# A pipelined cross-attention kernel: the turned x split one period sooner, another order on three engines, lead built up in steps

## Chip, cores and metric

The kernel runs on one core of a Trainium2 chip. The metric is the device time in microseconds of one execution, the median of several.

## What is computed

There are 64 batches. Each has x (128 tokens, 256 wide) and two side inputs, context and fside (128 tokens, 128 wide). x attends to each side input on its own, and both results are added to x. A normed dense layer closes with a residual:

```python
def _cma(x1, x2, ...):            # once with ctx, once with fside
    x1n = _ln(x1, ln1_g, ln1_b)
    x2n = _ln(x2, ln2_g, ln2_b)
    q, k, v = x1n @ Wq + bq, x2n @ Wk + bk, x2n @ Wv + bv
    attn = softmax(einsum('bqe,bke->bqk', q, k) * scale)
    return einsum('bqk,bke->bqe', attn, v) @ Wo + bo
output = out_a + out_v + text
residual = output
output = _ln(output, ln_g, ln_b) @ fc_W + fc_b
return output + residual
```

## The kernel before

Two batches make a pair, so there are 32 pairs. In a setup phase the weights are folded: q and k weights into one matrix m, v and output weights into o, the last norm's gain into f. Each of these is kept as a high and a low part in a reduced-precision format (F32R), and so are the activations that meet them: high times high, high times low and low times high are added up in PSUM. High parts are made by ScalarE (a copy), low parts by a subtraction on VectorE or GpSimd.

The main loop runs over periods t. Each engine has its own program, `period(t)`, and executes it strictly in order; semaphores tie them together. In period t an engine works on several pairs at once:

- SyncE issues all DMAs: `read_blocks(t+1)`, `write_blocks(t+2)`, the loads of a later pair, `store(t-4)`.
- GpSimd: `norm_scalars` (L362, the scale and offset of a norm, a chain of four small instructions, the second a pow), `x_low(t+1)` (L410), `normalise_c(t+3)` (cn, L390), `normalise_attn(t)` (L401).
- ScalarE, when settled: `yn_high(t-3)`, `take_attnT(t-1)`, `xn_high(t+1)` (L485), `normalise_x` (xn), `ac_high(t-1)`, `exponentials(t)`, `normalise_y(t-2)` (yn), `take_uT(t+1)`.
- VectorE, when settled: `add_result(t-4)`, `yn_low(t-3)`, `find_maxima(t)`, `turn_c(t+2)`, `ac_low(t-1)` (acT_lo), the statistics of a later x and raw pair, `invert_sums(t)`, `add_y(t-1)` with the statistics of y.
- TensorE, when settled: `turn_attn(t-1)` (transposes), `scores(t)`, attention times cn for t-1 (L1045), `dense(t-3)`, `project(t-1)`, `transform(t+1)` (u = m times x), `turn_yn(t-2)`.

"Settled" is t from 4 to 29 (L239). In the other periods TensorE runs transform, project, dense, and VectorE and ScalarE have other orders too.

x and cn must be transposed. cn from pair 2 on, and x from pair 10 on (`x_turned`, L223), are transposed with the help of DMA: VectorE transposes 32x32 blocks into `turned` (`turn_c`, L693, with x(p+1) beside c(p)), SyncE writes them to a DRAM buffer `scratch` (L300) and reads them back block by block into `mixed` (L311, four DMAs). Thus block p of `mixed` holds c(p) and x(p+1). Earlier pairs of x are transposed by TensorE (L1025) and their low part is made by VectorE (L802).

How far a stage runs ahead of t is told by `ahead(t, usual, since)` (L213): the usual lead before period `since`, both pairs in that period, one more afterwards. LOADS_AHEAD 3, STATS_AHEAD 4, SCALARS_AHEAD 5 and XN_AHEAD 6 are these periods. The period of STATS_AHEAD takes the statistics of two whole pairs, and that of SCALARS_AHEAD two chains of scalars, one right after the other. `stats` has two slots, so statistics wait for the norm of the pair before last (norm_ready).

## Time and profile before

| | |
|---|---|
| times of three runs | 261.75, 262.76, 262.80 us, median 262.76 |
| time of the profiled execution | 262.73 us |
| its span | 260.9 us |
| granted TensorE clock | full in all 40 slices |
| busy: TensorE matmul, weight load | 249.9 us (96%), 241.3 us (92%) |
| busy: VectorE, ScalarE, GpSimd | 216.7 (83%), 199.7 (77%), 195.3 us (75%) |
| DMA | 54.73 MB, queues 69% busy |

The span is the time from the first to the last instruction; the 1.8 us between it and the time lie around it. In the rows PE is a matmul and PEld a weight load of TensorE, DVE is VectorE, ACT ScalarE, POOL GpSimd and SPq SyncE's queue. A row of a timeline gives the start and the length of an instruction, or of several alike that follow each other ("x4"); lengths of neighbours overlap a little where an engine is pipelined.

### The profile page before, as it was taken

How to read it: one execution, taken by the hardware profiler on the slowest of the kernel's cores; microseconds unless marked ns; L12 is line 12 of the kernel's file. 1: busy time of each engine (PE TensorE's matmuls, PEld its weight loads, DVE VectorE, ACT ScalarE, POOL GpSimd, SP SyncE). 2: the span in 40 equal slices, each digit the busy share in tenths (PEclk: the TensorE clock that was granted, in tenths of full speed). 3: DMA queues.
4: the chain of work that ended last, by engine and by line, in shares of the span. 5: the costliest groups of instructions: out<-in, count | busy, mean ns of one | idle time of the engine just before them, and what ended most of it. 6: DMA issues, size and time to landing. Idle time of an engine off the chain costs nothing.

```text
span 260.9 us, 6560 instructions
## 1 busy us (share of the span) xinstructions
PE 249.9 (96%) x2046; PEld 241.3 (92%) x2046; DVE 216.7 (83%) x415; ACT 199.7 (77%) x566; POOL 195.3 (75%) x348
## 2 busy tenths in 40 slices
PE   7799889989999999999999999999999999999994
PEld 7777879989999999999999999999999999999984
DVE  3576987898798999999999999999999997774783
ACT  2676788877878988888888888988888888867750
POOL 1598897679556888888888889888888888745240
PEclk9999999999999999999999999999999999999999
DMA  6993364967757888988888888888897755552104
GB/s 179 311 279 97 104 169 124 265 175 204 197 157 218 268 255 249 275 268 264 246 266 265 265 250 262 261 262 251 257 281 249 235 182 187 182 157 68 44 27 137
DMA packets 61573, 54.73 MB, mean 210 GB/s; under 512 B 4705, under 2 KB 58721, under 8 KB 61538
## 3 DMA queue, kind: packets, MB, share of 16 engines
q1 hardware_dynamic: 61538, 54.30, 69.2%
q8 instruction: 17, 0.28, 0.5%
q14 instruction: 18, 0.15, 0.2%
HBM read 32.26 MB, written 22.02 MB: 208 GB/s over the span
## 4 chain that ended last, share of the span: by engine, by line
PE 70%; DVE 8%; POOL 7%; issue 4%; SPq 4%; DMA 3%; ACT 3%; POOLq 0%; DVEq 0%; ACTq 0%
PE bank_s L1011 9%; PE bank_ac L1046 9%; PE bank_y L994 6%; PE bank_y L989 5%; PE bank_u L980 5%; PE bank_y L990 5%; PE bank_u L975 4%; PE bank_u L976 4%; PE bank_pT L910 4%; PE bank_f L963 4%; PE bank_f L950 4%; PE bank_f L951 4%; PE bank_cT L933 4%; DMA raw<-in_fside 2%; POOL rstd L384 2%
## 5 line engine op out<-in xcount | busy, mean ns | idle before, releaser
L397 POOL TENSOR_SCALAR cn<-raw,rstd,offset 128x128 f32<-128x128 f32 x128 | 56.5, 462 | 0.7
L384 POOL TENSOR_TENSOR rstd<-var_eps,minus_half 128x8 f32<-128x8 f32 (+2 forms) x37 | 54.2, 1465 | 2.9
L527 ACT ACTIVATE exps<-bank_s,neg_max 128x128 f32<-128x128 f32 x128 | 45.5, 383 | 1.4 <-DVE neg_max L669 1.4
L405 POOL TENSOR_TENSOR attn<-exps,inv_sum 128x512 f32<-128x512 f32 x31 | 32.3, 1043 | 18.4 <-DVE inv_sum L685 17.5
L534 ACT ACTIVATE uT<-bank_u 128x512 f32<-128x512 f32 x32 | 19.2, 599 | 32.1 <-PE bank_u L980 32.1
L514 ACT ACTIVATE xn<-x_ring,offset,rstd 128x256 f32<-128x256 f32 x64 | 34.9, 604 | 2.3 <-POOL offset L388 2.3
L541 ACT ACTIVATE yn<-y,offset,rstd 128x256 f32<-128x256 f32 x63 | 35.2, 625 | 2.0 <-POOL offset L388 2.0
L1046 PE MATMUL bank_ac<-attnT,cn 128*128 128x128 f32 x256 | 35.4, 281 | 0.4 <-ACT attnT L499 0.4
L950 PE MATMUL bank_f<-f_hi,yT_hi 128*128 128x256 f32 x120 | 33.3, 300 | 0.0
L1011 PE MATMUL bank_s<-mixed,uT 128*128 128x128 f32 x240 | 33.3, 282 | 0.0
L975 PE MATMUL bank_u<-xT_hi,m_hi 128*128 128x256 f32 x128 | 33.3, 283 | 0.0
L989 PE MATMUL bank_y<-o_hi,acT_hi 128*128 128x256 f32 x126 | 32.9, 283 | 0.2 <-ACT acT_hi L521 0.2
L976 PE MATMUL bank_u<-xT_hi,m_lo 128*128 128x256 f32 x128 | 32.7, 279 | 0.0
L990 PE MATMUL bank_y<-o_lo,acT_hi 128*128 128x256 f32 x126 | 32.5, 281 | 0.0
L1046 PEld LDWEIGHTS bank_ac<-attnT,cn 128*128 128x128 f32 x256 | 31.0, 191 | 0.6 <-ACT attnT L499 0.6
L951 PE MATMUL bank_f<-f_lo,yT_hi 128*128 128x256 f32 x120 | 31.0, 280 | 0.0
L1011 PEld LDWEIGHTS bank_s<-mixed,uT 128*128 128x128 f32 x240 | 29.1, 191 | 1.5
L674 DVE TENSOR_TENSOR yT_lo<-bank_cT,yT_hi 128x512 fp32r<-128x512 f32 x29 | 20.0, 690 | 12.5 <-ACT yT_hi L483 12.4
L413 POOL TENSOR_TENSOR xT_lo<-mixed,xT_hi 128x512 fp32r<-128x512 f32 x22 | 28.7, 1304 | 1.3 <-ACT xT_hi L490 1.3
L527 ACT ACTIVATION_READ_ACCUMULATOR exps<-bank_s,neg_max 128x1 f32 x128 | 28.7, 224 | 0.0
L377 POOL TENSOR_TENSOR var_eps<-stats,counts_eps 128x8 f32<-128x8 f32 (+2 forms) x37 | 7.5, 204 | 26.5 <-DVE stats L743 18.8
L994 PE MATMUL bank_y<-o_hi,acT_lo 128*128 128x256 f32 x126 | 26.3, 290 | 0.5 <-DVE acT_lo L679 0.5
(152 smaller groups left out, 695.3 us busy)
## 6 DMA issues: line engine op xcount, KB each, us to landing
scratch<-turned SPq DMA_DIRECT2D x22, 512.0 KB, 3.0
mixed<-scratch SPq DMA_DIRECT2D x88, 128.0 KB, 3.5
x_ring<-in_x SPq DMA_DIRECT2D x32, 256.0 KB, 3.5
out<-result SPq DMA_DIRECT2D x31, 256.0 KB, 3.4
raw<-in_ctx SPq DMA_DIRECT2D x32, 128.0 KB, 3.4
raw<-in_fside SPq DMA_DIRECT2D x32, 128.0 KB, 3.4
scratch<-turned SPq DMA_DIRECT2D x8, 256.0 KB, 2.7
mixed<-scratch SPq DMA_DIRECT2D x32, 64.0 KB, 2.5
```

The lines of the kernel that those rows point to most:

```text
L384: pool.tensor_tensor(rstd[:, r, cols], var_eps[:, w, cols], minus_half[:, cols], ALU.pow).then_inc(rstd_done, 1)
L397: last = pool.tensor_scalar(cn[:, p % CN_RING, a, b, :], raw[:, p % RAW_RING, a, b, :], rstd[:, r, i:i + 1], offset[:, r, i:i + 1], ALU.mu ...
L527: last = act.activation(exps[:, w, i, :], bank_s[:, i * P:(i + 1) * P], ACT.Exp, bias=neg_max[:, w, i:i + 1], accum_out=exp_sum[:, w, i:i ...
L950: pe.matmul(o, yT_hi[slot][:, k, b, :], f_hi[:, k, :], start=(k == 0), stop=False)
L951: pe.matmul(o, yT_hi[slot][:, k, b, :], f_lo[:, k, :], start=False, stop=False)
L975: pe.matmul(u, m_hi[:, a, k, :], xT_hi[slot][:, k, :], start=(k == 0), stop=False)
L976: pe.matmul(u, m_lo[:, a, k, :], xT_hi[slot][:, k, :], start=False, stop=False)
L989: pe.matmul(o, acT_hi[slot][:, 2 * a + b, :], o_hi[:, a, :], start=(a == 0), stop=False)
L990: pe.matmul(o, acT_hi[slot][:, 2 * a + b, :], o_lo[:, a, :], start=False, stop=False)
L994: last = pe.matmul(o, acT_lo[slot][:, 2 * a + b, :], o_hi[:, a, :], start=False, stop=(a == 1))
L1011: last = pe.matmul(bank_s[:, at:at + P], uT[:, slot, a, b, :], cT_ab, start=True, stop=True)
L1046: last = pe.matmul(bank_ac[:, i * P:(i + 1) * P], cn[:, (t - 1) % CN_RING, i // 2, i % 2, :], attnT[:, v, i, :], start=True, stop=True)
```

## The change

- TensorE: no settled order any more. Every period runs transform, project, dense, so in t = 4 to 29 transform comes in front of project and dense.
- ScalarE, settled: attnT first, then yT_hi; uT in front of yn; the high part of the turned x is made as the last step of a period, for t+2 (`x_high`), not as the third step for t+1.
- GpSimd: scalars, cn, attn, then a second chain of scalars if there is one, then `x_low(t+2)` last, where `x_low(t+1)` stood between scalars and cn.
- VectorE, settled: turn_c in front of the maxima, then yT_lo, then the turning of x (`turn_x`, split off from turn_c), then acT_lo.
- Settled begins with t=9 instead of 4. In t = 4 to 8 VectorE and ScalarE keep the order of the first periods; there turn_x follows turn_c, behind acT_lo and the statistics.
- Lead: loads take their double step at t=2, the statistics of x at t=3, those of the raw inputs at t=4, scalars at t=5, xn at t=6. `stats` has four slots, and waits accordingly.
- The X_TURNED_EVERY parameter, which was 1, is gone; counts of waits that follow from it are written out.

```diff
@@ -42,9 +42,10 @@
 TURNED_ON_PE = 2
-LOADS_AHEAD, STATS_AHEAD, SCALARS_AHEAD, XN_AHEAD = 3, 4, 5, 6
-X_TURNED_FROM, X_TURNED_EVERY = 10, 1
-SETTLED = 4
+LOADS_AHEAD, X_STATS_AHEAD, RAW_STATS_AHEAD, SCALARS_AHEAD, XN_AHEAD = 2, 3, 4, 5, 6
+STATS_RING = 4
+X_TURNED_FROM = 10
+SETTLED = X_TURNED_FROM - 1
 
@@ -126,7 +127,7 @@
         y = sb("y", [P, RING, 2, DT])
-        stats = sb("stats", [P, 2, 4, 2, 3])
+        stats = sb("stats", [P, STATS_RING, 4, 2, 3])
         last_bn = sb("last_bn", [P, 2, 6])
@@ -222,11 +223,7 @@
 
-            return X_TURNED_FROM <= p < PAIRS and (p - X_TURNED_FROM) % X_TURNED_EVERY == 0
-
-        def turns_of_x(p):
-
-            return sum(not x_turned(q) for q in range(p + 1))
+            return X_TURNED_FROM <= p < PAIRS
 
@@ -366,8 +363,8 @@
                     pool.wait_ge(in_bn_done, k + 1)
-                squares = stats[:, w].rearrange("p i b s -> p (i b) s")[:, cols, 2]
-                mean = stats[:, w].rearrange("p i b s -> p (i b) s")[:, cols, 1]
+                squares = stats[:, k % STATS_RING].rearrange("p i b s -> p (i b) s")[:, cols, 2]
+                mean = stats[:, k % STATS_RING].rearrange("p i b s -> p (i b) s")[:, cols, 1]
                 add = counts_eps[:, cols]
@@ -414,22 +411,27 @@
 
+            def scalars(k, t):
+                y_pair = t - 2 if is_pair(t - 2) and k == y_chain(t - 2) else None
+                first, after = (0 if is_pair(k) else 6), (6 if y_pair is None else 8)
+                if first < after:
+                    norm_scalars(k, first, after, y_pair)
+
             def period(t):
+                chains = ahead(t, 3, SCALARS_AHEAD)
                 if t == 0:
                     normalise_attn(t)
-                for k in ahead(t, 3, SCALARS_AHEAD):
-                    y_pair = t - 2 if is_pair(t - 2) and k == y_chain(t - 2) else None
-                    first, after = (0 if is_pair(k) else 6), (6 if y_pair is None else 8)
-                    if first < after:
-                        norm_scalars(k, first, after, y_pair)
+                scalars(chains[0], t)
                 if t == 1:
                     normalise_attn(t)
-                if x_turned(t + 1):
-                    x_low(t + 1)
                 if is_pair(t + 3):
...
                     normalise_attn(t)
+                for k in chains[1:]:
+                    scalars(k, t)
+                if x_turned(t + 2):
+                    x_low(t + 2)
 
@@ -482,16 +484,15 @@
 
-            def xn_high(t, v):
-                p = t + 1
+            def x_high(p):
                 wait_pairs(act, u_done, p - 1)
...
                     act.wait_ge(mixed_in[(p - 1) % 2], mixes(p - 1))
-                    act.activation(flat(xT_hi[v]).rearrange("p (m i c) -> p m i c", m=4, i=4), turned_x(p),
+                    act.activation(flat(xT_hi[p % 2]).rearrange("p (m i c) -> p m i c", m=4, i=4), turned_x(p),
                                    ACT.Copy).then_inc(xhi_ready, 1)
                 else:
-                    act.wait_ge(xT_done, turns_of_x(p))
-                    act.activation(flat(xT_hi[v]), bank_xT[:, :], ACT.Copy).then_inc(xhi_ready, 1)
+                    act.wait_ge(xT_done, p + 1)
+                    act.activation(flat(xT_hi[p % 2]), bank_xT[:, :], ACT.Copy).then_inc(xhi_ready, 1)
 
@@ -509,7 +510,7 @@
                 elif p >= 2:
-                    act.wait_ge(xT_done, turns_of_x(p - 2))
+                    act.wait_ge(xT_done, p - 1)
                 for b in range(2):
@@ -562,12 +563,14 @@
                     return
+                if settled(t):
+                    take_attnT(t, v)
                 if is_pair(t - 3):
                     yn_high(t, v)
-                if 3 <= t < PAIRS - 1:
+                if 3 <= t < PAIRS - 1 and not settled(t):
                     take_attnT(t, v)
-                if is_pair(t + 1):
-                    xn_high(t, v)
+                if is_pair(t + 1) and not x_turned(t + 1):
+                    x_high(t + 1)
                 if t == -1:
@@ -587,13 +590,14 @@
                     normalise_x(t + 2)
-                y_first = t == 2 or settled(t)
-                if y_first:
+                if t == 2:
                     normalise_y(t)
...
                     take_uT(t, v)
-                if is_pair(t - 2) and not y_first:
+                if is_pair(t - 2) and not t == 2:
                     normalise_y(t)
+                if x_turned(t + 2):
+                    x_high(t + 2)
 
@@ -695,21 +699,23 @@
                                      cn[:, p % CN_RING].rearrange("p a b (j c) -> p (a b) j c", c=32))
-                if x_turned(p + 1):
-                    dve.wait_ge(xn_ready, p + 2)
-                    last = dve.transpose(turned[:, p % 2, :, 4:8, :].rearrange("p j m c -> p m j c"),
-                                         xn[:, (p + 1) % 2].rearrange("p k b (j c) -> p (k b) j c", c=32))
-                last.then_inc(turned_ready, 1)
+                if not x_turned(p + 1):
+                    last.then_inc(turned_ready, 1)
+
+            def turn_x(p):
+                dve.wait_ge(xn_ready, p + 1)
+                dve.transpose(turned[:, (p - 1) % 2, :, 4:8, :].rearrange("p j m c -> p m j c"),
+                              xn[:, p % 2].rearrange("p k b (j c) -> p (k b) j c", c=32)).then_inc(turned_ready, 1)
 
...
                 dve.wait_ge(loaded[p % X_RING], 48 * (p // X_RING + 1))
-                wait_pairs(dve, norm_ready, p - 1)
-                dve.bn_stats(stats[:, p % 2, 0].rearrange("p b s -> p (b s)"),
+                wait_pairs(dve, norm_ready, p - STATS_RING + 1)
+                dve.bn_stats(stats[:, p % STATS_RING, 0].rearrange("p b s -> p (b s)"),
                              x_ring[:, p % X_RING].rearrange("p b d -> p d b"))
...
                 for a in range(2):
-                    last = dve.bn_stats(stats[:, p % 2, 1 + a].rearrange("p b s -> p (b s)"),
+                    last = dve.bn_stats(stats[:, p % STATS_RING, 1 + a].rearrange("p b s -> p (b s)"),
                                         raw[:, p % RAW_RING, a, :, :].rearrange("p b d -> p d b"))
@@ -739,8 +745,8 @@
                 dve.wait_ge(y_ready, p + 1)
-                wait_pairs(dve, norm_ready, y_chain(p) - 1)
-                dve.bn_stats(stats[:, y_chain(p) % 2, 3].rearrange("p b s -> p (b s)"),
+                wait_pairs(dve, norm_ready, y_chain(p) - STATS_RING + 1)
+                dve.bn_stats(stats[:, y_chain(p) % STATS_RING, 3].rearrange("p b s -> p (b s)"),
                              y[:, p % RING].rearrange("p b d -> p d b")).then_inc(y_bn_done, 1)
@@ -794,6 +800,19 @@
                     add_result(t - 4)
+                if settled(t):
+                    turn_c(t + 2)
+                    find_maxima(t, w)
+                    yn_low(t, v)
+                    if x_turned(t + 3):
+                        turn_x(t + 3)
+                    ac_low(t, v)
+                    if is_pair(t + 5):
+                        x_stats(t + 5)
+                        raw_stats(t + 5)
+                    invert_sums(t, w)
+                    add_y(t - 1)
+                    return
                 if is_pair(t - 3):
@@ -815,24 +834,18 @@
                     raw_stats(2)
-                if settled(t):
-                    turn_c(t + 2)
-                    ac_low(t, v)
-                    for p in ahead(t, 4, STATS_AHEAD):
-                        if is_pair(p):
-                            x_stats(p)
-                            raw_stats(p)
-                    invert_sums(t, w)
-                    add_y(t - 1)
-                    return
-                if t >= -1 and is_pair(t + 4):
-                    x_stats(t + 4)
+                if t >= -1:
+                    for p in filter(is_pair, ahead(t, 4, X_STATS_AHEAD)):
+                        x_stats(p)
                 if is_pair(t - 1):
                     ac_low(t, v)
-                if t >= -1 and is_pair(t + 4):
-                    raw_stats(t + 4)
+                if t >= -1:
+                    for p in filter(is_pair, ahead(t, 4, RAW_STATS_AHEAD)):
+                        raw_stats(p)
                 if TURNED_ON_PE <= t + 2 < PAIRS and t >= 1:
                     turn_c(t + 2)
+                    if x_turned(t + 3):
+                        turn_x(t + 3)
                 if is_pair(t):
@@ -1052,12 +1065,6 @@
                     pe.wait_ge(lo_made, 1)
-                if settled(t):
-                    dense(t - 3, v)
-                    project(t - 1, v)
-                    transform(t + 1, v)
-                    turn_yn(t - 2, w)
-                    return
                 if is_pair(t + 1):
...
                 if t == 1:
```

## Rows read from the trace of the kernel before

**Rows 1.** Table of stretches: start:end, length, busy us (and instructions) of PE, PEld, DVE, ACT, POOL, then clock, DMA share, GB/s.

```profile
46.00:54.00 8.00, 7.56 (x67) 7.32 (x65) 7.31 (x15) 6.36 (x18) 4.88 (x9) 1.00 0.88 243
54.00:62.00 8.00, 7.59 (x65) 7.36 (x66) 7.38 (x14) 5.94 (x18) 7.17 (x15) 1.00 0.70 197
62.00:70.00 8.00, 8.00 (x66) 7.60 (x67) 6.36 (x13) 6.74 (x19) 5.06 (x10) 1.00 0.62 176
70.00:78.00 8.00, 7.73 (x68) 7.52 (x66) 7.17 (x14) 6.12 (x19) 5.06 (x10) 1.00 0.59 174
78.00:85.50 7.50, 7.23 (x62) 7.02 (x61) 6.67 (x14) 5.62 (x18) 4.79 (x8) 1.00 0.82 234
85.50:234.20 148.70, 148.70 (x1262) 147.27 (x1261) 132.81 (x243) 123.58 (x356) 128.42 (x206) 1.00 0.80 245
```

**Rows 2.** Waits of weight loads, 46 to 90 us: total us, times, longest.

```profile
PEld bank_pT L910 <- POOL attn L405: 1.3, 2, 0.9
PEld bank_y L994 <- DVE acT_lo L679: 1.2, 3, 0.5
```

**Rows 3.** Timeline of one middle period: start us, length us, engine, line, operation.

```profile
142.14 0.47 PEld L910 LDWEIGHTS bank_pT<-ident,attn 128*128 128x128 f32 x4
...
146.45 0.19 PEld L994 LDWEIGHTS bank_y<-o_hi,acT_lo 128*128 128x128 f32 x1
...
145.75 0.65 DVE L679 TENSOR_TENSOR acT_lo<-bank_ac,acT_hi 128x512 fp32r<-128x512 f32 x1
```

**Rows 4.** Timeline of ScalarE, same period; in brackets its idle time before, and the releaser.

```profile
142.01 0.60 ACT L534 ACTIVATE uT<-bank_u 128x512 f32<-128x512 f32 x1 [1.13 <-PE bank_u L980]
...
146.81 0.64 ACT L541 ACTIVATE yn<-y,offset,rstd 128x256 f32<-128x256 f32 x1
```

**Rows 5.** SyncE's reads of mixed at 148.91, and the time of L311 to landing, 146 to 151 us.

```profile
148.91 1.80 SPq L311 DMA_DIRECT2D mixed<-scratch  x4
...
DMA to landing us min/median/max: 3.5/3.8/4.3
```

**Rows 6.** Timeline of GpSimd, same period as rows 3.

```profile
144.71 1.30 POOL L413 TENSOR_TENSOR xT_lo<-mixed,xT_hi 128x512 fp32r<-128x512 f32 x1
...
147.85 1.04 POOL L405 TENSOR_TENSOR attn<-exps,inv_sum 128x512 f32<-128x512 f32 x1
```

**Rows 7.** Costliest groups of the page: total busy us, mean ns of one, idle us before.

```profile
L397 POOL TENSOR_SCALAR cn<-raw,rstd,offset 128x128 f32<-128x128 f32 x128 | 56.5, 462 | 0.7
L384 POOL TENSOR_TENSOR rstd<-var_eps,minus_half 128x8 f32<-128x8 f32 (+2 forms) x37 | 54.2, 1465 | 2.9
```

**Rows 8.** Timeline of GpSimd and VectorE near 26 us, in the start.

```profile
25.27 2.18 POOL L397 TENSOR_SCALAR cn<-raw,rstd,offset 128x128 f32<-128x128 f32 x4
...
25.94 0.76 DVE L663 SCALAR_TENSOR_TENSOR f_lo<-f,f_hi 128x512 fp32r<-128x512 f32 x1
```

**Rows 9.** Timeline: SyncE's reads of block 4, and the weight loads of scores(4).

```profile
39.56 1.75 SPq L311 DMA_DIRECT2D mixed<-scratch  x4
...
46.85 0.75 PEld L1011 LDWEIGHTS bank_s<-mixed,uT 128*128 128x128 f32 x6
```

**Rows 10.** Timeline of t=3: acT_lo on VectorE, and the weight load that needs it.

```profile
42.32 0.67 DVE L679 TENSOR_TENSOR acT_lo<-bank_ac,acT_hi 128x512 fp32r<-128x512 f32 x1
...
43.16 0.19 PEld L994 LDWEIGHTS bank_y<-o_hi,acT_lo 128*128 128x128 f32 x1
```

**Rows 11.** Timeline of VectorE, t=4: inv_sum.

```profile
52.88 0.16 DVE L685 RECIPROCAL inv_sum<-exp_sum 128x4 f32<-128x4 f32 x1
```

**Rows 12.** Timeline: turn_attn's first loads in t=7 and t=9 (cut windows), inv_sum of t=7.

```profile
69.73 0.25 PEld L910 LDWEIGHTS bank_pT<-ident,attn 128*128 128x128 f32 x2
...
85.51 0.14 PEld L910 LDWEIGHTS bank_pT<-ident,attn 128*128 128x128 f32 x1
...
75.98 0.17 DVE L685 RECIPROCAL inv_sum<-exp_sum 128x4 f32<-128x4 f32 x1
```

**Rows 13.** Timeline of weight loads in t=30: the load of u that waited.

```profile
237.62 0.30 PEld L980 LDWEIGHTS bank_u<-xT_lo,m_hi 128*128 128x128 f32 x2 [0.45 <-POOL xT_lo L413]
```

## The prediction

> **What bounds the kernel now.** I read the table of stretches first. Two columns speak of TensorE: the matmul column and the weight-load column. From 85.5 to 234.2 us, 21 periods, weight loads fill 147.27 of 148.70 us at full clock, while VectorE, ScalarE and GpSimd have 15 to 25 us of idle time each [rows 1]. A period takes 148.7/21 = 7.08 us there and is made of TensorE's own instructions: nothing that moves work on the other engines can shorten it by more than its 1.4 us of holes. Between 46 and 85.5 us the picture differs: weight loads leave 0.68, 0.64, 0.40, 0.48 and 0.48 us open in five slices, 2.68 us together [rows 1]. So the change can win in the build-up and at the end, and can only hold or lose in the long middle.
>
> The matmul column would make the build-up's holes 0.44 + 0.41 + 0 + 0.27 + 0.27 = 1.4 us, half of that [rows 1]. The Trainium skill (Perfetto Trace Analysis, "Identifying the Most-Contended Engine") calls matmul busy time a bad measure and wants the weight-load share; the slice 62 to 70, full by the one and 0.40 us short by the other, bears it out. By the matmul column the most that the build-up could give back would be 1.4 us instead of 2.7.
>
> Then the list of waits of weight loads, 46 to 90 us, names these holes: turn_attn waits for GpSimd's attn twice (0.9 and 0.4), and the projection for acT_lo of VectorE three times (1.2), 2.5 of the 2.7 us [rows 2]; the rest is a wait for acT_hi in t=6. I number periods by t; positions are counted from the first weight load of turn_attn in that period.
>
> **The middle, part by part.** One period there begins at 142.14.
>
> TensorE: transform (u) moves in front of the projection and the dense layer. The same matmuls run, so the sum is 0. The projection stays where it was, since u and dense are equally long; dense now ends right in front of turn_yn instead of 2.9 us before it. add_result, first on VectorE in the next period, may then wait some 0.1 us; VectorE has idle time before find_maxima, so 0.
>
> acT_lo is the edge that decides. Before, VectorE starts it at 145.75 and ends at 146.40; its weight load starts at 146.45 [rows 3]. There is no slack at all. Ahead of it stood maxima, turn_c, turn_x; now stand maxima, yn_low, turn_x. The one swapped for the other is a pass over 128x512 like acT_lo itself (0.65 us [rows 3]); I take them as equal, so acT_lo does not move. If turn_x came late by d, every one of 20 periods would grow by d. It waits for xn, which ScalarE now reaches after attnT and yT_hi instead of uT, yT_hi, attnT and xT_hi; I find xn done no later than before. I take 0. The bounds are -0.07 a period (all of the 1.4 us of holes) and +0.05, that is -1.4 to +1.0 us.
>
> ScalarE: uT now waits for nothing, because u is done 2.8 us sooner. The 1.13 us that ScalarE stood idle at 142.01 for bank_u [rows 4] go, but ScalarE is not the bound: 0. Its work is 7.1 - 1.13 = 5.95 us a period. attnT, now first, can start when the transposes are through, at +0.75 (0.47 of loads [rows 3] and some 0.3 until the results stand), so the queue ends at about +6.7 to +6.85. Its last piece is x_high(t+2), 0.64 of it, from +6.2. In front of that is yn, done at +6.3 instead of +5.8 (a first half of it at 146.81, [rows 4]), since uT (0.60) is ahead of it. turn_yn, 0.45 long and right before the next turn_attn, loads at +6.65. A slack of 0.35 is left: 0. Behind x_high wait attnT of the next period, which cannot start before 7.1 + 0.75 = +7.85, and GpSimd's x_low.
>
> The queue of SyncE is not changed in the middle. The four reads of mixed for block t+1 start here at 148.91, the last some 1.4 us later, and land 3.5 to 4.3 us after issue [rows 5]: at 154.6 at the latest, which is +5.4 of the period that began at 149.24. x_high wants them at +6.2. Slack 0.8, and 1.0 more before attnT is pushed: 0. Before, the same data was wanted only a period later; the scores of t+1 still want the cn part then.
>
> GpSimd: x_low (1.30 [rows 6]) moves from in front of cn to behind attn [rows 6]. attn stays at its place, released by inv_sum: it ends at 148.89, 0.35 before turn_attn [rows 6]. x_low then waits for x_high, runs from about +6.85 to +8.15, and the next scalars (the pow of 1.46 [rows 7] and three short instructions, about 2.5) and cn (56.5/128 x 4 = 1.77 [rows 7]) end at +12.4, that is +5.3 of the next period, before attn's turn at +5.7. Slack 0.4: 0.
>
> Can the move make x_low longer? One row says that a GpSimd instruction group can be stretched: four cn took 2.18 us while VectorE ran f_lo, against those 1.77 [rows 8]. With 0.4 us added, GpSimd's slack of 0.4 is just used up, and the price is about 0. The Trainium skill (SBUF — State Buffer, "Who interferes with whom") says that VectorE and GpSimd block each other if the VectorE instruction has two inputs in SBUF; f_lo has, so the row agrees. The VectorE work that x_low now meets (the statistics of y, add_result) has at most one operand from SBUF, so by that page the 0.4 is 0. I count it as a small part of the slow rival only.
>
> **The build-up.** The double steps of lead are spread: loads at t=2, x statistics at t=3, raw statistics at t=4, scalars at t=5 behind attn, xn at t=6 as before. Until t=8 the order on VectorE and TensorE is now that of the first periods.
>
> The wider ring of statistics takes away waits for norm_ready that did not end last before, and costs nothing: 0.
>
> SyncE, t=2: load(9) brings three DMAs forward by a period, in front of the reads of block 4, which stood at 39.56 [rows 9]. Three issues take 1.7 us, so the last read goes at about 42.7 and lands by 46.2 with the 3.5 us of [rows 5]; scores(4) loads at 46.85 [rows 9]: 0.
>
> t=3: x_stats(8) goes in front of acT_lo. That one was done at 42.99 for a load at 43.16 [rows 10]; a step of 0.62 later it is late by 0.5. Loss 0.5.
>
> t=4: one x_stats less before inv_sum (-0.62), all of it 0.5 later: inv_sum at 52.75 in place of 52.88 [rows 11], so attn and turn_attn come 0.1 sooner. The loss of t=3 is swallowed in the 0.9 us that TensorE waited here. Sum -0.1.
>
> t=5: the second chain of scalars (its pow alone some 1.4 [rows 7]) is behind attn now. The 0.4 us wait goes. Sum -0.5.
>
> t=6: ScalarE still makes two xn ahead of acT_hi: its 0.4 us [rows 1] stay. yn, now behind uT, may cost 0.1: 0 taken.
>
> t=7, t=8: the two periods took 85.51 - 69.73 = 15.78, 7.89 each, 0.48 of it waiting for acT_lo behind turn_c and turn_x [rows 1, 12]. That wait goes, acT_lo is in front of them. But what these periods are really bound by is VectorE: inv_sum stands at 75.98 = +6.25 [rows 12], behind the same instructions, and attn ends 1.3 us later. The next turn_attn comes at +7.6, not at 7.89 - 0.48 = +7.4. So 0.3 each: sum -1.1. Bounds: -0.3 (nothing gained in these two, and 0.2 more lost) and -1.5 (the full 0.48 each).
>
> Transition, t=8 and 9: turn_x(10) ends late in t=7 (+6.2), so block 9 is written, read and landed about 8 us later, at t=8 +6.7, where ScalarE reaches x_high(10) at +6.45. x_high(10) ends 0.4 us before ScalarE can start the next attnT: 0, up to 0.5 if both transfers take the longest times seen.
>
> **The end.** In t=30 the weight load of u waited 0.45 us for x_low(31) [rows 13]. That is done a period sooner now. Next in line are uT, which ScalarE reaches after the exponentials at 238.8 and ends 0.1 before scores(31) wants it, and attn(30), also within 0.1. I take -0.4, from 0 to -0.45.
>
> **Sum.** -1.1 + 0 - 0.4 = -1.5 us. The profiled execution took 262.73 us with a span of 260.9; its span becomes 259.4 and its time 261.2. The median of the three runs, 262.76, is the same number within 0.03. Forecast 261.2 us, own range 260.6 to 261.8.
>
> **Rivals.** *More is won.* VectorE does not bind t=7 and t=8 and acT_lo comes a little sooner in the middle: half of the middle's holes is -0.7; -1.5 - 0.4 - 0.7 = -2.6, 260.1 us. For it: acT_lo has zero slack, so each bit gained there counts. Against: the instructions in front of it are equally long.
>
> *The gain is not made* (the change does not do what it says). The delay at t=3 is not absorbed because attn is late anyway, the transition costs 0.5, VectorE is no lighter: -0.3 - 0.4 + 0.5 = -0.2: 262.5 us. For it: VectorE does the same work in the build-up, and the gain hangs on waits of 0.1 to 0.5.
>
> *The edge shifts.* turn_x starts 0.05 later, 20 x 0.05 = 1.0: 262.2 us, no difference to be measured. For it: zero slack in [rows 3].
>
> *Slower.* The last step of ScalarE's period gets the data too late. If mixed lands after about +6.6, 1.2 us later than in [rows 5], x_high drags x_low, scalars, cn and attn beyond GpSimd's slack, and after +7.2 attnT too; each period then grows by the excess. From 0.15 us a period on, the result is slower by over 0.5%; at 0.2 us it is 20 x 0.2 = 4.0: 261.2 + 4.0 = 265.2 us. For it: ScalarE, GpSimd and the transfers now form one chain with slacks of 0.35 to 0.8. Against: every reading lands in time.
>
> **Chances.** Forecast 0.45, more 0.18, gain not made 0.17, edge 0.12, slower 0.08. A measurement of this kernel can tell about 0.5%, 1.3 us, from no change: faster means under 261.45, which holds four fifths of the forecast and all of "more": 0.54. Same: the rest of the forecast, the two middle cases and a little of slower: 0.39. Slower: 0.07. The range for 8 in 10 takes the forecast, most of "more" and both middle cases: 259.9 to 262.8.
>
> **What would show it.** Right: turn_attn of t=9 at about 84.4 in place of 85.51; a hole of 0.5 at the projection of t=3 and of about 0.3 before turn_attn at t=5; none in u at t=30; 7.05 to 7.1 us a period between. Wrong: holes in the middle in front of turn_yn, turn_attn or the load of acT_lo, ScalarE waiting for a DMA before x_high in every period, or t=7 and t=8 still at 7.9.

## The result

| | us |
|---|---|
| before, median of 4 runs | 262.66 (261.75 to 262.80) |
| changed, median of 4 runs | 259.25 (258.90 to 259.76) |
| ratio, 95% interval | 0.988 (0.9865 to 0.9895) |
| profiled execution of the changed kernel: time, span | 259.76, 258.0 |
| weight loads | 239.0 us, 93% |
| VectorE, ScalarE, GpSimd | 84%, 78%, 75% |
| later comparison of the same two kernels on another occasion | 258.98 against 262.32, ratio 0.988 (0.986 to 0.990) |

Faster by 3.4 us (1.2%), where 1.5 was forecast. The sign and most parts of the build-up and the end came out as forecast; the middle, forecast at 0, did not, and the time lies below the stated range of 259.9 to 262.8.

The table of stretches of the changed kernel, with the columns of [rows 1]; the first five stretches are t=4 to t=8, then comes t=9, then t=10 to 29 (the borders are rounded to some 0.1 us):

```profile
46.80:54.40 7.60, 7.60 (x67) 7.36 (x65) 6.90 (x14) 6.01 (x17) 5.04 (x9) 1.00 0.45 129
54.40:61.70 7.30, 7.27 (x63) 7.28 (x64) 6.69 (x14) 6.13 (x17) 5.45 (x11) 1.00 0.71 197
61.70:69.60 7.90, 7.88 (x67) 7.49 (x66) 6.68 (x13) 6.87 (x19) 6.48 (x12) 1.00 0.58 165
69.60:77.10 7.50, 7.50 (x67) 7.34 (x65) 6.80 (x13) 6.00 (x17) 5.03 (x9) 1.00 0.65 185
77.10:84.50 7.40, 7.40 (x65) 7.31 (x64) 6.96 (x14) 6.13 (x17) 5.03 (x9) 1.00 0.87 246
84.50:92.10 7.60, 7.43 (x62) 6.95 (x60) 7.20 (x14) 6.11 (x18) 6.21 (x11) 1.00 0.98 289
92.10:231.70 139.60, 139.33 (x1199) 138.98 (x1200) 125.00 (x231) 118.74 (x339) 121.47 (x198) 1.00 0.82 252
```

The last row is the surprise. The 20 middle periods take 139.6 us, 6.98 each, and 6.95 where nothing is late; before they took 7.08. Weight loads now fill 138.98 of 139.60 us.

Taken from the first weight load of turn_attn in each period, the two profiled executions compare like this (us; t=3 begins at 38.67 before and at 39.04 after, which is scatter of the start, 38.38 in another execution of the changed kernel; the last row is taken to the ends of the spans, 260.9 and 258.0):

| stretch | before | after | difference | forecast |
|---|---|---|---|---|
| t=3 | 7.31 | 7.76 | +0.45 | +0.5 |
| t=4 | 8.23 | 7.62 | -0.61 | -0.6 |
| t=5 | 7.72 | 7.28 | -0.44 | -0.4 |
| t=6 | 7.80 | 7.88 | +0.08 | 0 |
| t=7, t=8 | 15.78 | 14.98 | -0.80 | -0.6 |
| t=9 | 7.06 | 7.60 | +0.54 | 0 |
| t=10 to 29 | 141.67 | 139.58 | -2.09 | 0 |
| t=30 to the end | 26.66 | 26.26 | -0.40 | -0.4 |
| sum | | | -3.27 | -1.5 |

### The profile page after: what moved, and what is told of

It reads as the page before. It is cut to its first block, busy times and chain, and to the rows that moved or that the text cites. A ratio compares the mean times of both kernels' runs of the same rounds, so it can differ in the third digit from the quotient of the medians.

```text
span 258.0 us, 6558 instructions
## 1 busy us (share of the span) xinstructions
PE 246.3 (95%) x2046; PEld 239.0 (93%) x2046; DVE 215.9 (84%) x415; ACT 200.5 (78%) x566; POOL 194.4 (75%) x348
## 4 chain that ended last, share of the span: by engine, by line
PE 63%; POOL 12%; DVE 8%; issue 7%; SPq 4%; DMA 3%; ACT 1%; POOLq 0%; DVEq 0%; ACTq 0%
PE bank_ac L1059 8%; PE bank_s L1024 8%; PE bank_y L1007 5%; PE bank_pT L923 4%; PE bank_y L1002 4%; PE bank_y L1003 4%; PE bank_u L993 4%; PE bank_u L988 4%; PE bank_u L989 4%; PE bank_f L964 4%; POOL rstd L381 4%; PE bank_f L976 4%; PE bank_f L963 4%; PE bank_cT L946 4%; POOL cn L394 3%
## 5 line engine op out<-in xcount | busy, mean ns | idle before, releaser
L988 PE MATMUL bank_u<-xT_hi,m_hi 128*128 128x256 f32 x128 | 35.9, 303 | 0.1
L410 POOL TENSOR_TENSOR xT_lo<-mixed,xT_hi 128x512 fp32r<-128x512 f32 x22 | 28.0, 1273 | 8.4 <-ACT xT_hi L491 7.6
L500 ACT ACTIVATE attnT<-bank_pT 128x512 f32<-128x512 f32 x32 | 19.1, 596 | 19.0 <-PE bank_pT L923 18.8
L1024 PE MATMUL bank_s<-mixed,uT 128*128 128x128 f32 x240 | 31.7, 275 | 0.0
L673 DVE TENSOR_REDUCE neg_max<-bank_s 128x4 f32<-128x512 f32 x32 | 22.0, 689 | 10.8 <-PE bank_s L1024 10.8
L963 PE MATMUL bank_f<-f_hi,yT_hi 128*128 128x256 f32 x120 | 30.9, 280 | 0.0
L528 ACT ACTIVATION_READ_ACCUMULATOR exps<-bank_s,neg_max 128x1 f32 x128 | 28.0, 219 | 0.0
L713 DVE BATCH_NORM_STATS2 stats<-x_ring 128x6 f32<-128x512 f32 x32 | 22.3, 698 | 4.5 <-DMA raw<-in_fside 4.5
L993 PE MATMUL bank_u<-xT_lo,m_hi 128*128 128x256 f32 x128 | 25.6, 282 | 0.3 <-DVE xT_lo L821 0.3
```

Source lines behind the costliest of these rows:

```text
L528: last = act.activation(exps[:, w, i, :], bank_s[:, i * P:(i + 1) * P], ACT.Exp, bias=neg_max[:, w, i:i + 1], accum_out=exp_sum[:, w, i:i ...
L963: pe.matmul(o, yT_hi[slot][:, k, b, :], f_hi[:, k, :], start=(k == 0), stop=False)
L988: pe.matmul(u, m_hi[:, a, k, :], xT_hi[slot][:, k, :], start=(k == 0), stop=False)
L993: last = pe.matmul(u, m_hi[:, a, k, :], xT_lo[slot][:, k, :], start=False, stop=(k == KT - 1))
L1024: last = pe.matmul(bank_s[:, at:at + P], uT[:, slot, a, b, :], cT_ab, start=True, stop=True)
```

## Where the middle's time came from

Scores of a period need uT. In the kernel before, u was the last big block of TensorE's period, and uT could only follow it. ScalarE made yT_hi and attnT behind uT, and attention times cn needs attnT. Timelines of ScalarE, weight loads and VectorE in the kernel before, in the period of [rows 3], and from its costliest groups of weight loads (86 to 234 us) the row of the scores, whose last number is the idle time in front of them:

```profile
142.68 0.19 PEld L1011 LDWEIGHTS bank_s<-mixed,uT 128*128 128x128 f32 x1
...
142.98 0.60 ACT L499 ACTIVATE attnT<-bank_pT 128x512 f32<-128x512 f32 x1
143.64 0.97 PEld L1046 LDWEIGHTS bank_ac<-attnT,cn 128*128 128x128 f32 x8
143.88 0.69 DVE L669 TENSOR_REDUCE neg_max<-bank_s 128x4 f32<-128x512 f32 x1
144.52 0.19 PEld L950 LDWEIGHTS bank_f<-f_hi,yT_hi 128*128 128x128 f32 x1
...
L1011 PEld LDWEIGHTS bank_s<-mixed,uT 128*128 128x128 f32 x168 | 20.3, 191 | 1.4
```

By [rows 4] uT ended at 142.01 + 0.60 = 142.61, and scores load 0.07 later, at +0.54. attnT ended at 143.58, and attention times cn loads 0.06 later, at +1.50. The next block, dense, begins at +2.38. The same places in a middle period of the changed kernel (the same kinds of timelines):

```profile
124.52 0.63 ACT L535 ACTIVATE uT<-bank_u 128x512 f32<-128x512 f32 x1
...
126.92 0.47 PEld L923 LDWEIGHTS bank_pT<-ident,attn 128*128 128x128 f32 x4
127.36 0.19 PEld L1024 LDWEIGHTS bank_s<-mixed,uT 128*128 128x128 f32 x1
...
127.67 0.60 ACT L500 ACTIVATE attnT<-bank_pT 128x512 f32<-128x512 f32 x1 [0.52 <-PE bank_pT L923]
128.32 0.97 PEld L1059 LDWEIGHTS bank_ac<-attnT,cn 128*128 128x128 f32 x8
128.56 0.69 DVE L673 TENSOR_REDUCE neg_max<-bank_s 128x4 f32<-128x512 f32 x1 [0.46 <-PE bank_s L1024]
129.21 0.19 PEld L988 LDWEIGHTS bank_u<-xT_hi,m_hi 128*128 128x128 f32 x1
...
130.40 0.65 DVE L683 TENSOR_TENSOR acT_lo<-bank_ac,acT_hi 128x512 fp32r<-128x512 f32 x1
...
131.10 0.19 PEld L1007 LDWEIGHTS bank_y<-o_hi,acT_lo 128*128 128x128 f32 x1
```

uT ends 2.2 us ahead of its use. Scores load at +0.44, 0.10 sooner in every period. attnT waits only for its transposes, ends at +1.35, and attention times cn loads at +1.40. The next block, now u, begins at +2.29. So 0.09 to 0.10 us a period were won by the time the next block begins. The experiments below divide them: u back in its old place alone costs 0.03 of it, yT_hi ahead of attnT alone 0.04, both together 0.10.

acT_lo starts at +3.48 instead of +3.61 and its load at +4.18 instead of +4.31. Of this 0.13, 0.10 is the maxima, which start 1.20 us behind the first load of the scores in both kernels. The other 0.03 lies in VectorE's stretch from the maxima to acT_lo, 1.84 us instead of 1.87, in which yT_lo took the place of turn_c. No run tests this last part by itself. Together 0.13 x 20 = 2.6 us.

The list of waits has no line for the middle of the kernel before. The loads of turn_attn last 0.14 us and start 0.11 apart, so neighbours overlap by 0.03, and the 0.10 of waiting in front of the scores left 0.07 idle. Other loads last 0.19 and start 0.12 apart; they overlap by 0.07, and a wait of 0.03 for acT_lo left nothing. But the group row above has 1.4 us of idle time in front of the scores: these are all of the 1.4 us of holes of [rows 1], 0.07 in each period, at one place.

## What went against it

The slow rival's chain (ScalarE's last step, GpSimd and the transfers) exists: it closes twice in the first trace. Timelines of ScalarE, GpSimd and the weight loads of the changed kernel, first at t=8 to 10, then at t=18 to 20:

```profile
84.95 0.63 ACT L491 ACTIVATE xT_hi<-mixed 128x512 fp32r<-128x512 f32 x1 [1.46 <-DMA mixed<-scratch]
...
86.12 0.30 PEld L1059 LDWEIGHTS bank_ac<-attnT,cn 128*128 128x128 f32 x2 [0.20 <-ACT attnT L500]
...
91.06 1.05 POOL L402 TENSOR_TENSOR attn<-exps,inv_sum 128x512 f32<-128x512 f32 x1
...
92.16 0.14 PEld L923 LDWEIGHTS bank_pT<-ident,attn 128*128 128x128 f32 x1 [0.46 <-POOL attn L402]
...
155.03 0.63 ACT L491 ACTIVATE xT_hi<-mixed 128x512 fp32r<-128x512 f32 x1 [1.09 <-DMA mixed<-scratch]
155.74 1.26 POOL L410 TENSOR_TENSOR xT_lo<-mixed,xT_hi 128x512 fp32r<-128x512 f32 x1 [1.33 <-ACT xT_hi L491]
...
161.14 1.04 POOL L402 TENSOR_TENSOR attn<-exps,inv_sum 128x512 f32<-128x512 f32 x1
...
162.24 0.20 PEld L923 LDWEIGHTS bank_pT<-ident,attn 128*128 128x128 f32 x2 [0.45 <-POOL attn L402]
```

At t=8 ScalarE waits 1.46 us for mixed, because VectorE turned x(10) behind the statistics in t=7; attnT is then late for its use (0.20) and attn a period later (0.46). At t=18 the transfer landed at +7.2, and the same path costs 0.45 us in front of turn_attn of t=20, two periods on (t=19 took 7.50). In the second profiled execution of the same kernel the first pair is there again (t=9 took 7.63), the hole at t=20 is not (t=19 took 6.97). The first is made by the order, as an experiment below shows. The second is not pure chance: in the six further traces below that keep u first, x sooner and the store in its place, t=19 took 7.23, 6.95, 7.08, 7.28, 7.41 and 7.28, so it is missing in one of them and stands at the same period in five, with 0.1 to 0.5 us. Why the blocks come late in t=18, of all periods, no run shows.

## Experiments

Each ratio is to the kernel before, measured beside it on the same chip.

**The changed kernel again**, as ground for its variants.

> The changed kernel once more, as the ground for its variants on this chip. Both theories: 259.3 us, within 0.3% (0.988 of the kernel before). Middle periods (t=10 to 29) 6.95 us where nothing is late. What is open: whether the two holes of 0.45 us in front of turn_attn (t=10 and t=20 in the first trace) stand at the same places. The late block in t=8 and t=9 follows from the order of VectorE and should come again; the one near t=18 is chance of the transfers and should move or vanish.

Measured: 258.98 us (258.71 to 259.46), ratio 0.988 (0.986 to 0.990). t=9 took 7.63, and t=10 to 29 took 139.19 us, 6.96 each.

**u last again**, from t=9 to 29.

```diff
+                if settled(t):
+                    dense(t - 3, v)
+                    project(t - 1, v)
+                    transform(t + 1, v)
+                    turn_yn(t - 2, w)
+                    return
...
-                if t == 2:
+                if t == 2 or settled(t):
                     normalise_y(t)
+                if settled(t) and x_turned(t + 2):
+                    x_high(t + 2)
                 if is_pair(t + 1):
                     take_uT(t, v)
...
```

> The changed kernel with u put back behind dense and project on TensorE from t=9 to 29, and uT back behind yn and x_high on ScalarE. Theory A (the middle was won because scores(t) waited 0.10 us for uT in every period): that wait is back, scores load at +0.54 instead of +0.44, periods are 7.05 to 7.10 instead of 6.95, 20 x 0.10 to 0.14 = 2.0 to 2.8 us: 261.3 to 262.1 us. Theory B (the middle was won by acT_lo, which has a new order in front of it on VectorE): the order on VectorE is kept here, so the periods stay at 6.95 to 7.0 and the time at 259.3 to 260.

Measured: 265.53 us, ratio 1.0125 (1.011 to 1.014). More than either theory gave. Weight loads and attnT of one of its middle periods:

```profile
149.90 0.14 PEld L925 LDWEIGHTS bank_pT<-ident,attn 128*128 128x128 f32 x1
...
150.44 0.19 PEld L1026 LDWEIGHTS bank_s<-mixed,uT 128*128 128x128 f32 x1
...
150.64 0.60 ACT L500 ACTIVATE attnT<-bank_pT 128x512 f32<-128x512 f32 x1 [0.28 <-PE bank_pT L925]
152.22 0.19 PEld L965 LDWEIGHTS bank_f<-f_hi,yT_hi 128*128 128x128 f32 x1
...
152.98 0.19 PEld L978 LDWEIGHTS bank_f<-f_hi,yT_lo 128*128 128x128 f32 x1 [0.22 <-DVE yT_lo L680]
```

Scores are back at +0.54, as theory A said. But attnT, still first, starts at +0.74 as in the changed kernel, and the next block begins at +2.32: of the 0.10 that the scores lost, only 0.03 is left there. Dense, early again, now waits for yT_lo, which VectorE makes behind the maxima in the new order: that load stands 0.76 us behind dense's first, where the same load of u in the changed kernel stands 0.47 behind u's first. This costs 0.29, of which 0.22 shows as idle time. The period is 6.95 + 0.03 + 0.29 = 7.27. Theory B, which kept 6.95 to 7.0, is out; theory A's price of 0.10 for the wait of the scores alone is too high.

**u last and yT_lo ahead of the maxima.**

```diff
-                    turn_c(t + 2)
-                    find_maxima(t, w)
                     yn_low(t, v)
+                    find_maxima(t, w)
+                    turn_c(t + 2)
```

> As the run with u last, and VectorE makes yT_lo ahead of the maxima again, as in the kernel before, so that dense does not wait 0.22 us for it. Theory A (scores' wait for uT is what the middle won, the 0.22 was a side effect of the new order on VectorE): periods of 7.05 to 7.09 in place of 7.27, scores still at +0.54, 20 x 0.2 = 4 us less than with u last: 261.3 to 262.0 us. Theory B (x sooner or attnT first give part of the 0.13 by themselves): periods of 7.00 or less, below 260.8 us.

Measured: 275.27 us, ratio 1.048 (1.046 to 1.050), periods of 7.79. A miss of both theories: I had put back VectorE's order, not ScalarE's. List of waits, 99 to 235 us, that is t=11 to 28 (total us, times, longest):

```profile
DVE yT_lo L680 <- ACT yT_hi L485: 25.0, 18, 1.4
...
PEld bank_y L1009 <- DVE acT_lo L685: 12.4, 17, 0.7
PE bank_y L1009 <- DVE acT_lo L685: 9.0, 17, 0.5
```

VectorE stands 1.4 us in front of yT_lo, since ScalarE makes yT_hi behind uT and attnT; the maxima queue behind that wait, and acT_lo comes late for project. Each of the two orders is only good with the other.

**u last with all orders of the middle put back**; x stays one period sooner. Beside the two edits above, attnT goes behind yT_hi again:

```diff
-                if settled(t):
-                    take_attnT(t, v)
                 if is_pair(t - 3):
                     yn_high(t, v)
-                if 3 <= t < PAIRS - 1 and not settled(t):
+                if 3 <= t < PAIRS - 1:
                     take_attnT(t, v)
```

> The changed kernel with u last again and, from t=9 on, yT_hi ahead of attnT and yT_lo ahead of the maxima as well: all orders of the middle are those of the kernel before, and only the high and low part of x are still made a period sooner, c is turned as before. Theory A (the middle's gain is the 0.10 that scores waited for uT, and 0.03 for acT_lo behind it): both are back, scores load at +0.54, periods of 7.05 to 7.10, some 2.5 us more than the changed kernel: 261.5 us. Theory B (a part of the 0.13 comes from x being sooner): periods of 6.98 to 7.03, 260.2 to 260.8 us.

Measured: 261.35 us, ratio 0.996 (0.995 to 0.998). ScalarE and weight loads of a middle period:

```profile
134.46 0.60 ACT L535 ACTIVATE uT<-bank_u 128x512 f32<-128x512 f32 x1 [0.75 <-PE bank_u L993]
...
134.59 0.14 PEld L923 LDWEIGHTS bank_pT<-ident,attn 128*128 128x128 f32 x1
...
135.13 0.19 PEld L1024 LDWEIGHTS bank_s<-mixed,uT 128*128 128x128 f32 x1
...
136.98 0.19 PEld L963 LDWEIGHTS bank_f<-f_hi,yT_hi 128*128 128x128 f32 x1
...
138.38 0.19 PEld L1002 LDWEIGHTS bank_y<-o_hi,acT_hi 128*128 128x128 f32 x1
...
138.86 0.30 PEld L1007 LDWEIGHTS bank_y<-o_hi,acT_lo 128*128 128x128 f32 x2
```

uT ends at 135.06, scores load 0.07 later, at +0.54; the next block begins at +2.39. Most periods take 7.06 to 7.10, and the time is 2.4 us above the changed kernel's 258.98; t=10 and t=13 are longer by 0.5 us together, since blocks came late. Theory A holds for the 0.10: it comes from the orders of the middle, not from x being sooner. It fails for acT_lo: the load stands at +4.27, 0.48 behind the first of the projection, as in the changed kernel, and not at +4.31. The build-up alone, below, has the same orders of the middle without x sooner; there acT_lo loads at +4.31 and periods take 7.11 against 7.07 here. So x sooner by itself gives the middle about 0.04 a period. In the trace turn_x takes 0.67 us here and 0.71 there; why is open.

**u first, but x not sooner** (the kernel before, the settled branch of TensorE left out, uT ahead of yn on ScalarE).

> The kernel before with u in front of project and dense on TensorE in all periods, and uT in front of yn on ScalarE; the high and low part of the turned x stay where they were. If x one period sooner is what makes the new order possible, u wants x_low at +2.76, and it ends at +3.87 in the trace of the kernel before: 1.1 us lost in each of 20 periods, about 22 us, less the 0.1 for uT: some 280 us. If GpSimd can shift under the new order and the wait is shorter, 265 to 275 us. If x did not need to be sooner, 260 to 261 us.

Measured: 281.93 us (two executions), ratio 1.075 (1.072 to 1.078), middle periods of 8.05. Its waits, 99 to 235 us, that is t=11 to 27:

```profile
PEld bank_u L980 <- POOL xT_lo L413: 16.5, 17, 1.0
```

As worked out from [rows 3, 6]: u stands 1 us in front of x_low in each period. x one period sooner gives little time of its own (the 0.04 above); it is what the new order needs.

**The old steps of lead** in the changed kernel.

```diff
-LOADS_AHEAD, X_STATS_AHEAD, ... = 2, 3, ...
+LOADS_AHEAD, X_STATS_AHEAD, ... = 3, 4, ...
-                scalars(chains[0], t)
+                for k in chains:
+                    scalars(k, t)
...
-                for k in chains[1:]:
-                    scalars(k, t)
```

> The changed kernel with the old steps of lead: loads at t=3, statistics of x and raw both at t=4, the second chain of scalars right behind the first and ahead of attn. Theory A (the build-up wins 0.6 us by t=6 with the steps): t=3 takes 7.31 again (no hole at the projection), t=4 and t=5 lose 0.7 to 1.1, together +0.6: 259.9 us. Theory B (most of the build-up's gain comes from the order of VectorE and TensorE in t=4 to 8, the steps only shift where it waits): 259.3 us, no difference.

Measured: 259.60 us (258.97 to 260.67), ratio 0.990 (0.988 to 0.993); the changed kernel had 258.98 and 0.988. The intervals overlap; the trace decides. t=3, 4 and 5 took 7.30, 8.23 and 7.72 instead of 7.78, 7.62 and 7.28: 23.25 against 22.68, 0.57 us for theory A. t=7 and 8 took the same 7.54 and 7.45 in both: they come from the order, not from the steps. In its trace t=9 took 7.98 instead of 7.63, a larger hole.

**The build-up alone**: the kernel before with the new leads, four slots of statistics, the second scalars behind attn, and

```diff
-SETTLED = 4
+SETTLED = 9
```

> The kernel before with the steps of lead, the four slots of statistics, and the settled order from t=9 instead of t=4 on all engines; the order of the middle and the turned x stay as they were. Theory A (the build-up wins by itself, the middle by the place of u): t=9 begins some 1.3 us sooner, counted from t=3, and then periods of 7.05 to 7.11 follow: 261.0 us. There is no hole at t=9 and t=10, since x(10) is wanted a period later here. Theory B (part of the build-up's gain is made only by the order of the middle): 261.6 us or more.

Measured: 261.72 us, ratio 0.998 (0.996 to 1.000). From t=3 to t=9 it took 45.55 us, as the changed kernel (45.54) and 1.3 less than before (46.84). t=9 took 7.01, without the hole. But the middle periods took 7.11 nearly throughout, where the kernel before alternated between 7.05 and 7.11; 20 x 0.025 = 0.5 us of the 1.3 were given back there. By the medians the build-up by itself is worth 0.6 us, with an interval from 0 to 1.2: the number of theory B, though the build-up itself won what theory A says. In both kernels u begins at +5.25; in the short periods of the kernel before turn_yn follows 0.04 us sooner behind it (+6.64 instead of +6.68). Why the loads of u are closer together in those is open.

**c and x turned earlier** in t=7 and 8.

```diff
+                if turns_x:
+                    turn_c(t + 2)
+                    turn_x(t + 3)
                 if t >= -1:
                     for p in filter(is_pair, ahead(t, 4, RAW_STATS_AHEAD)):
                         raw_stats(p)
...
```

> The changed kernel; in t=7 and 8 VectorE turns c and x in front of the raw statistics instead of behind them (0.7 us sooner). Theory A (blocks 9 and 10 come too late for ScalarE's last step in t=8 and t=9, and that makes the holes of 0.21 at t=9 and 0.45 at t=10): x_high(10) and x_high(11) start up to 0.7 sooner, the holes shrink or go, t=9 takes 7.0 to 7.2 instead of 7.60: 258.8 us, 0.2% less. Theory B (the holes come from GpSimd's load of work at that place): no difference, 259.3 us.

Measured: 258.19 us, ratio 0.9865 (0.983 to 0.990). ScalarE and turn_attn at t=9 and t=10:

```profile
83.22 0.64 ACT L491 ACTIVATE xT_hi<-mixed 128x512 fp32r<-128x512 f32 x1 [0.85 <-DMA mixed<-scratch]
...
89.96 0.63 ACT L491 ACTIVATE xT_hi<-mixed 128x512 fp32r<-128x512 f32 x1 [0.41 <-DMA mixed<-scratch]
...
83.45 0.14 PEld L925 LDWEIGHTS bank_pT<-ident,attn 128*128 128x128 f32 x1
...
90.44 0.14 PEld L925 LDWEIGHTS bank_pT<-ident,attn 128*128 128x128 f32 x1
```

The waits for mixed shrink from 1.46 and 1.04 us in the first trace to 0.85 and 0.41, t=9 takes 6.99 instead of 7.60 and 7.63 in the two traces of the changed kernel, and no hole is left there: theory A. The intervals of the two ratios overlap; it is the trace that decides. A repetition, below, gave 258.33.

**The store ahead of the write** on SyncE, t=8 to 29.

```diff
+                if is_pair(t - 4) and early_store(t):
+                    store(t - 4)
                 if TURNED_ON_PE <= t + 2 < PAIRS:
                     write_blocks(t + 2)
...
```

> The changed kernel; from t=8 to 29 SyncE issues the store of the result in front of the write of the blocks instead of behind it. Theory A (a late landing of mixed, +7.2 at t=18, cost 0.5 us by way of x_high, x_low, scalars, cn and attn; the store's 256 KB compete with the read): mixed lands some 0.3 us sooner, the late hole goes, 258.8 us. Theory B (the middle's hole is chance, or the store stands in no one's way): within 0.2 us of the changed kernel, 259.3 us. If the store makes the write late, because it waits for add_result: slower, 260 us or more.

Measured: ratio 1.002 (0.999 to 1.005), so 3.5 us or more worse than the changed kernel; its 12 executions scatter from 261.03 to 265.41, and the profiled one is the longest of them. ScalarE's wait for mixed and SyncE's for the write, t=11 to 29, then the time from issue to landing of the write (L297) in this run and in the changed kernel again:

```profile
ACT xT_hi L496 <- DMA mixed<-scratch: 18.9, 17, 2.3
...
SPq L308 <- DMA scratch<-turned: 35.8, 18, 3.3
...
DMA to landing us min/median/max: 3.4/4.6/5.3
...
DMA to landing us min/median/max: 2.7/3.3/4.0
```

Theory A fails. The store does not free the reads, it makes mixed late 17 times, and the middle's periods scatter from 6.9 to 8.2. The slow chain is thus near: waits of up to 2.3 us for the blocks close it. The time came out as in the third case of the expectation, but not for its reason: the list of SyncE's waits has none for the result. The write, issued 0.5 us behind the 256 KB store, lands after 4.6 us in the median instead of 3.3; the reads themselves do not take longer (2.8 instead of 3.4). SyncE waits for the write to land before it issues the reads, 35.8 us in all against 13.9, and so comes to the next store and write when the blocks have long been turned: it waited 0.5 us in all for VectorE's blocks, 29.6 in the changed kernel.

**Both.**

> turn_early and store_first together. If their gains are separate they add: 258.3 us where each gave 0.5; if both only free the same late transfers, no better than the better one, 258.8 us; 259.3 us if neither does anything.

Measured: 260.61 us, ratio 0.992 (0.989 to 0.995). t=9 took 7.29, and late periods of 7.3 to 7.9 come between others of 6.9. None of the three expected numbers came: the loss of the store outweighs the gain of the earlier turning.

**yT_hi ahead of attnT** in the changed kernel.

> The changed kernel with yT_hi in front of attnT on ScalarE again, in all periods. Theory A (attnT has no slack, so whatever stands in front of it costs): attnT starts at +1.2 instead of +0.75, ends at +1.8 where its use loads at +1.40: 0.4 a period, 20 x 0.4 = 8 us: 267 us. Theory B (ScalarE is idle for 1 us ahead of attnT, and yT_hi fits into that idle time, since its transposes come 0.45 sooner): attnT at +0.8, no more than 0.05 a period, 259.3 to 260.3 us. I hold B likelier.

Measured: 259.47 us (259.39 to 260.25), ratio 0.9905 (0.989 to 0.992); periods of 6.99 against 6.96. Weight loads of a middle period:

```profile
133.54 0.47 PEld L921 LDWEIGHTS bank_pT<-ident,attn 128*128 128x128 f32 x4
...
135.87 0.19 PEld L986 LDWEIGHTS bank_u<-xT_hi,m_hi 128*128 128x128 f32 x1
```

Scores stay at +0.44. The loads of attention times cn stand at +1.45 instead of +1.39, and the next block begins at +2.33. Theory B, with its 0.03 a period: attnT first is worth some 0.6 us by itself, more or less what the runs can resolve.

The start of the block behind attention times cn in the five orders, from the rows shown:

| run | u | ScalarE | scores | next block |
|---|---|---|---|---|
| changed | first | attnT, yT_hi | +0.44 | +2.29 |
| u last again | last | uT, attnT, yT_hi | +0.54 | +2.32 |
| yT_hi ahead of attnT | first | yT_hi, attnT | +0.44 | +2.33 |
| all orders of the middle put back | last | uT, yT_hi, attnT | +0.54 | +2.39 |
| before | last | uT, yT_hi, attnT | +0.54 | +2.38 |

The wait of the scores alone costs 0.03, attnT behind one more copy alone 0.04, and with u last and attnT behind two copies it is 0.09 to 0.10.

**c and x turned earlier, again**, as ground for the next two.

> The run with c and x turned earlier in t=7 and 8 once more, as the ground for the next two on the same chip. 258.2 us, t=9 at 7.0 us without holes.

Measured: 258.33 us, ratio 0.983 (0.981 to 0.986). t=9 took 7.03; t=19 took 7.28, the late blocks of t=18 again.

**Double steps behind what TensorE waits for**: at t=3 the second statistics of x behind acT_lo, at t=6 the second xn at the end of ScalarE's period.

```diff
-                    for p in filter(is_pair, ahead(t, 4, X_STATS_AHEAD)):
+                    for p in filter(is_pair, ahead(t, 4, X_STATS_AHEAD)[:1]):
                         x_stats(p)
                 if is_pair(t - 1):
                     ac_low(t, v)
+                for p in filter(is_pair, second_x):
+                    x_stats(p)
...
```

> turn_early, and two double steps of lead are put behind what TensorE waits for: at t=3 the second statistics of x go behind acT_lo, at t=6 the second xn goes to the end of ScalarE's period. Theory A (the holes of 0.45 at t=3 and of 0.2 + 0.2 at t=6 are on the path): both go, t=3 takes 7.3 instead of 7.78 and t=6 7.3 to 7.5 instead of 7.87: 0.8 us less, 257.4 us. Theory B (as in the lead test, the work is the same for VectorE, so what t=3 gains is waited for again in front of turn_attn of t=5): 0.4 us less or nothing.

Measured: 257.57 us, ratio 0.982 (0.980 to 0.984). t=3 took 7.46 instead of 7.77, t=6 7.31 instead of 7.89: 0.9 us in the trace, 0.8 in the medians. Theory A, though some of t=3 is left, since attn is then what turn_attn waits for.

**The second raw statistics at the end of t=4 too.**

> As steps_later, and at t=4 the second raw statistics go to the end of VectorE's period. Theory A (turn_attn of t=5 waits 0.26 for attn because of them): that hole goes, 257.1 us, unless result and yT_lo of t=5 come late in their place. Theory B (VectorE is full there, the wait only moves by a period): same as steps_later.

Measured: 257.35 us, ratio 0.981 (0.979 to 0.983). t=4 took 7.28 instead of 7.54, as theory A says; t=9 took 7.34 in its profiled execution, so the medians differ by 0.2 only, within their scatter. It has the lowest median of all: 1.9% under the kernel before, and by the two ratios 0.7% under the changed kernel.

## Why the prediction was wrong

**What bounds the kernel.** The step that failed is "nothing that moves work on the other engines can shorten it by more than its 1.4 us of holes", and with it the middle's 0. TensorE has the most work in the middle, but in each period it was held up by ScalarE, in front of the scores (uT) and of attention times cn (attnT). 2.1 us were won there in spite of a hole of 0.5 in t=19, and 2.5 in the execution without it. I read the share of weight loads as a measure of idle time, with the Trainium skill (Perfetto Trace Analysis, "Identifying the Most-Contended Engine") behind it. It was better than the matmul column, which was at 100% in the middle [rows 1], but it too counts a load as busy while the next is already due. And I did not ask where the 1.4 us stood. All of it was in front of the scores, 0.07 a period, and [rows 3, 4] give the cause: uT ends at 142.61, and the scores load at 142.68.

**uT.** "ScalarE is not the bound: 0" is the term in which the 0.10 belonged. I asked what ScalarE's wait costs ScalarE, and not who waits for uT and for what stands behind it in ScalarE's queue. With all orders of the middle put back and x still sooner the kernel took 2.4 us more. Only 0.03 of the 0.10 is the wait of the scores by itself; the rest goes with attnT, which stood behind uT and yT_hi.

**acT_lo.** "acT_lo does not move" took the instructions in front of it as equally long, which they nearly are (1.84 us instead of 1.87), but the maxima start with the scores, so acT_lo followed them 0.10 sooner. The bound of -0.07 a period was too small for the sum of 0.13, for the reason above. The rival "more is won" had the right sign and the wrong mechanism as far as its middle is concerned: it gave the middle 0.7 us, half of the holes, and looked for it at acT_lo.

**The build-up.** -1.3 for -1.1, with each part near its forecast (table above). The largest difference is in t=7 and 8, -0.80 for -0.6. VectorE does bound them, as said: turn_attn waited 0.18 us for attn behind t=7 and 0.13 behind t=8.

**Transition.** "0, up to 0.5" was +0.54: the four reads of t=8 landed 3.6 to 4.6 us after issue, where the prediction's rows had 3.5 to 4.3, and the way through x_low and attn cost more than that through attnT, which was the one I had priced.

**Middle risks.** yn, the queue of GpSimd and the moved x_low cost nothing in ordinary periods. x_low took 1.26 to 1.28 us in its new place, 1.30 before, so the stretching of 0.4 did not come. What the Trainium skill says in SBUF — State Buffer, "Who interferes with whom" (a VectorE instruction with two inputs in SBUF contends with GpSimd's reads) agrees with that: beside x_low run the statistics of y, add_result and turn_c, with at most one input in SBUF. The slack of 0.8 for mixed was not always there: the wait of 1.09 us at t=18 shows it.

**The end.** -0.4, as forecast; t=30 itself gave 0.5.

**The sum.** That it missed by some 2 us and not by more is in part luck: the middle gave 2.6 us where nothing was late and 0 was forecast, and the holes of t=9 and t=19 took 1.1 of it back.

## What to carry to other kernels

When one engine looks full, still ask where its last holes stand: group its instructions and look for idle time that gathers in front of one of them. Compare the spacing at each border between its blocks with the spacing inside them, and look for an operand that is finished just before it is used. The list of waits named nothing here, the group row named 1.4 us in front of the scores, and more was won there than those 1.4. Move a block by its consumers on all engines: the orders of TensorE, of ScalarE's copies and of VectorE's low parts in the middle were worth 0.9% together, and half of them put back cost 2.5 to 6%. Where a lead is built up, put the extra piece behind what the bounding engine waits for, and check the first periods in which a longer chain is used.

## What the runs showed that I had not expected

The busy share of weight loads can hide waits, by as much as neighbouring loads overlap: 0.10 us of waiting behind loads that overlap by 0.03 left 0.07 idle, 0.29 behind loads that overlap by 0.07 left 0.22, and 0.03 behind those left nothing. A wait at one border is partly made up at the next: scores 0.10 later made the next block only 0.03 later, as long as attnT was in time. A chain over two periods with slacks of 0.35 to 0.8 us runs free in most periods and passes on what exceeds them: 1.09 us of ScalarE's wait became 0.45 us of TensorE two periods later. Issuing one 256 KB store of SyncE ahead of a write made the write land 1.3 us later in the median, and ScalarE waited for its blocks 17 times in 19 periods.
